# Key heads 4 to 7 placed by DMA, and layer norms expressed through centred weights, diagonal matrices and a scaling after the product

**Profile.** One profiled execution on the slowest core, in us unless ns is written; L12 is line 12 of the kernel. 1 busy time (PEld: TensorE's weight loads), 2 busy tenths in 40 slices (PEclk: granted clock), 3 DMA queues, 4 the chain that ended last, 5 costly groups with the idle time before them and its releaser, 6 DMA issues.

```text
span 233.9 us, 4615 instructions
## 1 busy us (share of the span) xinstructions
PE 224.8 (96%) x1494; PEld 173.6 (74%) x1494; DVE 202.8 (87%) x508; ACT 168.1 (72%) x498; POOL 91.3 (39%) x163
## 2 busy tenths in 40 slices
PE   7999898899999999999999999999999999999995
PEld 2797576567776677676866678888888888888885
DVE  3679888986998989999898878999999994999886
ACT  2267355799869987899979999567558766666660
POOL 6200215648895867276834849923000000000000
PEclk9999999999999999999999999999999999999999
DMA  6920000000320300020000313321110004322001
GB/s 178 355 70 4 0 0 0 1 3 0 98 85 3 92 0 3 0 92 1 3 0 4 90 28 127 121 48 45 45 46 0 3 0 149 123 68 69 0 3 45
DMA packets 9463, 11.71 MB, mean 50 GB/s; under 512 B 720, under 2 KB 6096, under 8 KB 9312
## 3 DMA queue, kind: packets, MB, share of 16 engines
q1 hardware_dynamic: 9008, 11.16, 15.1%
q10 hardware_dynamic: 432, 0.27, 0.4%
HBM read 10.87 MB, written 0.56 MB: 49 GB/s over the span
## 4 chain that ended last, share of the span: by engine, by line
PE 80%; DVE 8%; ACT 7%; issue 2%; DMA 1%; POOL 0%; SPq 0%; ACTq 0%; DVEq 0%
PE bank L960 7%; PE bank L936 7%; PE bank L1048 6%; PE bank L1051 6%; PE bank L1036 6%; PE bank L1049 6%; PE bank L1038 6%; PE bank L1037 6%; PE bank L985 5%; PE bank L894 3%; ACT early_prob L589 3%; PE bank L905 3%; PE bank L942 2%; PE bank L1093 2%; ACT probT L545 2%
## 5 line engine op out<-in xcount | busy, mean ns | idle before, releaser
L619 ACT ACTIVATE hb<-bank,pk 128x512 f32<-128x512 f32 x64 | 43.0, 702 | 21.2 <-PE bank L1038 21.0
L1526 DVE TENSOR_TENSOR hlo<-hb,hhi 128x512 fp32r<-128x512 f32 x64 | 45.1, 727 | 3.4 <-ACT hhi L622 2.3
L589 ACT ACTIVATE prob<-bank,negmax 128x192 f32<-128x192 f32 (+1 forms) x64 | 29.2, 497 | 5.1 <-DVE negmax L1476 5.0
L1476 DVE TENSOR_REDUCE negmax<-bank 128x2 f32<-128x384 f32 (+2 forms) x48 | 29.5, 634 | 3.1 <-PE bank L942 2.9
L435 POOL TENSOR_TENSOR w_lo<-w_raw,w_hi 128x256 fp32r<-128x256 f32 x32 | 25.3, 790 | 2.6
L1048 PE MATMUL bank<-hhi,w_hi 128*128 128x512 f32 (+2 forms) x68 | 25.9, 381 | 0.0
L1051 PE MATMUL bank<-hlo,w_hi 128*128 128x512 f32 (+2 forms) x68 | 25.8, 379 | 0.0
L1049 PE MATMUL bank<-hhi,w_lo 128*128 128x512 f32 (+2 forms) x68 | 25.8, 379 | 0.0
L1036 PE MATMUL bank<-xhi,w_hi 128*128 128x512 f32 x64 | 25.4, 396 | 0.0
L545 ACT ACTIVATE probT<-bank 128x512 f32<-128x512 f32 x38 | 22.9, 640 | 3.4 <-PE bank L960 1.8
L1038 PE MATMUL bank<-xhi,w_lo 128*128 128x512 f32 x64 | 25.0, 390 | 0.0
(11 more groups left out here) (160 smaller groups left out, 525.9 us busy)
## 6 DMA issues: line engine op xcount, KB each, us to landing
w_raw<-w SPq DMA_DIRECT2D x16, 256.0 KB, 3.0
comb_b<-routes SPq DMA_DIRECT2D x16, 256.0 KB, 3.2
pk<-packed SPq DMA_DIRECT2D x1, 1280.0 KB, 8.6
pk<-packed SPq DMA_DIRECT2D x1, 560.0 KB, 5.6
xs<-x SPq DMA_DIRECT2D x3, 128.0 KB, 2.9
out<-acc SPq DMA_DIRECT2D x3, 128.0 KB, 1.7
xs<-x ACTq DMA_DIRECT2D x1, 128.0 KB, 3.1
pk<-packed ACTq DMA_DIRECT2D x1, 68.0 KB, 2.5
```

What stands on the lines that cost most here:

```text
L589: last = nc.scalar.activation(prob_of(n, u)[:, of], lane[n][u % 2][:, of], ACT.Exp, bias=negmax[n][:, unit_query(u), h:h + 1], accum_out=s ...
L619: nc.scalar.activation(hb[blk % 2][:, j, :], h_bank[j][:, :], ACT.Relu, bias=bias).then_inc(h_ready, 1)
L1476: V.tensor_reduce(negmax[n][:, unit_query(u), heads[0]:heads[-1] + 1], lane[n][u % 2][:, :].rearrange("q (h k) -> q h k", h=len(heads))[:, ...
L1526: V.tensor_tensor(hlo[blk % 2][:, j, :], hb[blk % 2][:, j, :], hhi[blk % 2][:, j, :].bitcast(F32), ALU.subtract).then_inc(hlo_ready, 1)
```

**Timings so far.**

- time, median of 3 runs: 235.51 us (235.11 to 235.87)
- profiled execution's own time: 235.9 us, span 233.9 us
- PE busy: 224.8 us, 96% of the span
- DVE busy: 202.8 us, 87%
- ACT busy: 168.1 us, 72%
- POOL busy: 91.3 us, 39%
- chain of waits by engine: PE 80%, DVE 8%, ACT 7%, issue 2%, DMA 1%
- granted TensorE clock: full in every slice

**Task.**

```python
def _ln_t(v, eps=1e-05):
    m = jnp.mean(v, axis=-1, keepdims=True)
    s = jnp.var(v, axis=-1, keepdims=True)
    return (v - m) / jnp.sqrt(s + eps)

t = _to_tokens(x)                                   # 4 x 256 x 128
t = t + _L2_attn_ref(_ln_t(t), Wq, Wk, Wv, Wo)      # 8 heads of 16, window of 64 keys
t = t + _L2_ffn_ref(_ln_t(t), weight, bias)         # y = h @ w_eff + bias, then clip and round to sevenths
t = t + _L3_attn_ref(_ln_t(t), W_K, W_Q, W_V, W_O)  # 8 heads of 16, causal
t = t + _L3_ffn_ref(_ln_t(t), W_router, W1, b1, W2, b2)   # top 2 of 8 experts

# _L2_ffn_ref: w_eff = (weight + (sign(weight - mean(weight)) - weight)) * mean(abs(weight))
```

**Modification.**

- Heads 4 to 7 of `kM` are zeroed once on POOL for each lane; then, in each pass, SP issues one SBUF to SBUF transfer a head (32 rows of 1 KB) from `k_parts`. The weights are laid out so that a head's rows are contiguous, and both halves of `k_parts` are written with one sign rule. The two heads of `kM` that remain besides those of unit 0 go to POOL, for even and odd images; DVE and ACT write two heads a call, once a pass.
- The mean is taken out in the weights: the weights of queries, keys, values, and the FFN's are multiplied once by a centring matrix on PE and copied back (ACT, DVE).
- Norms j = 0 of images 2 and 3 and j = 2 of all images: POOL writes a diagonal matrix of `rstd` into `ht`, and PE turns and scales in one matmul of `t` with it. Norms j = 1: `t` is turned as it is, and `rstd` is multiplied on the product, where the bias is added. Norms j = 0 of images 0 and 1 and j = 3 stay.
- Six idle matmuls behind `group_stats(1, 0)` give way to the centring products. In POOL's list `masked_keys(0, 2)` and `(0, 3)` stand two calls earlier, and the waits `after_norm` go, but for j = 3.

```diff
-    cq=256, ck=256, cv=128, co=128, causal0=64, causal1=128, headmask=8, router=8,
-    iota=8, b1=E * HC, b2=E,
+    cq=256, ck=256, cv=128, co=128, causal0=64, causal1=128, headmask=8, halves=2, router=8,
+    centre=128, iota=8, b1=E * HC, b2=E,
...
+        IS_LOW, SIGNED_SCALE = const("halves", 0, 1), const("halves", 1, 2)
...
+        FFN_WEIGHT_BESIDE = (0, 2)
+        NORMED_HERE = ((0, 0), (3, 0), (3, 1))
+        SCALED_IN_TURN = ((0, 1), (2, 0), (2, 1))
...
+            def load_next_weights(e):
+                sp.wait_ge(w_ready, PIECES * (e - 1))
+                load_weights(e)
+
+            def place_keys(a, n):
+
+                l = n % 2
+                sp.wait_ge(kM_zeroed[l], 1)
+                sp.wait_ge(k_parts_ready[l], passed(a, n) + 1)
+                for h in range(HG, HEADS):
+                    rows = slice(HP * (h % HG), HP * (h % HG) + HP)
+                    sp.dma_start(kM[l][rows, h, :].bitcast(F32), k_parts[l][rows, h // HG, :].bitcast(F32)
+                                 ).then_inc(kM2_ready[l], 16)
+
             load_weights(0)
             load_weights(1)
-            for e in range(2, E):
-
-                sp.wait_ge(w_ready, PIECES * (e - 1))
-                load_weights(e)
+            place_keys(0, 1)
+            place_keys(0, 0)
+            load_next_weights(2)
+            place_keys(0, 2)
+            place_keys(0, 3)
+            load_next_weights(3)
+            load_next_weights(4)
+            place_keys(1, 1)
+            place_keys(1, 0)
+            load_next_weights(5)
+            place_keys(1, 3)
+            place_keys(1, 2)
+            load_next_weights(6)
+            load_next_weights(7)
...
+            def zero_keys(l):
+
+                if l == 0:
+                    pool.wait_ge(s0_full, B)
+                G.memset(kM[l][:, HG:HEADS, :].bitcast(F32), 0.0).then_inc(kM_zeroed[l], 1)
+
+            zero_keys(1)
...
+            def scales(j, n):
+
+                pool.wait_ge(ln_rstd[n % 2], normed(j, n))
+                for i in range(TT):
+                    last = G.tensor_scalar(ht[n][:, i, :], ident, rstd[n][:, i:i + 1], 1.0, ALU.mult, ALU.mult)
+                last.then_inc(ln_diag[n % 2], 1)
...
-                for h in range(HG, HEADS):
-                    last = G.tensor_scalar(kM[n % 2][:, h, :], k_parts[n % 2][:, h // HG, :].bitcast(F32),
+                for h in unit_heads(n, 2):
+                    last = G.tensor_scalar(kM[n % 2][:, h, :], k_parts[n % 2][:, 0, :].bitcast(F32),
                                            const("headmask", h, h + 1), 1.0, ALU.mult, ALU.mult)
-                last.then_inc(kM2_ready[n % 2], 1)
+                last.then_inc(kM_more_ready[n % 2], 1)
...
-            after_norm(0, 3)
+            scales(0, 2)
+            scales(0, 3)
...
+            scales(2, 1)
             power(2, 0)
-            after_norm(2, 0)
-            after_norm(2, 1)
+            scales(2, 0)
...
+            def centred_weights():
+
+                act.wait_ge(centre_full, 1)
+                copy(pk[:, AT["aq"]:AT["av"]], two[0][0][:, :]).then_inc(centred, 1)
+                act.wait_ge(centre_full, 2)
+                copy(pk[:, AT["cq"]:AT["cv"]], two[1][0][:, :]).then_inc(centred, 1)
+                act.wait_ge(centre_full, 3)
+                copy(const("av"), two[3][1][:, 0:128])
+                copy(const("cv"), two[3][1][:, 128:256]).then_inc(centred, 1)
...
-                copy(q_hi[n % 2][:, :, :], lane[n][0][:, :].rearrange("r (g t) -> r g t", g=2), float(HD) ** -0.5
+                copy(q_hi[n % 2][:, :, :], lane[n][0][:, :].rearrange("r (g t) -> r g t", g=2), SIGNED_SCALE
                      ).then_inc(q_hi_ready[n % 2], 1)
 
-            def masked_keys(a, n, pair):
+            def masked_keys(a, n):
 
                 act.wait_ge(k_parts_ready[n % 2], passed(a, n) + 1)
-                for h in unit_heads(n, 2 * pair):
+                for h in unit_heads(n, 0):
...
-                pe.wait_ge(ln_h[n % 2], normed(j, n))
+                if j == 1:
+                    pe.wait_ge(t_ready[n % 2], passed(0, n) + 1)
+                elif (j, n // 2) in SCALED_IN_TURN:
+                    pe.wait_ge(ln_diag[n % 2], scaled(j, n))
+                else:
+                    pe.wait_ge(ln_h[n % 2], written(j, n))
...
-                    last = nc.tensor.transpose(norm_bank(j, n)[:, i * 128:(i + 1) * 128], ht[n][:, i, :], ident)
+                    dst = norm_bank(j, n)[:, i * 128:(i + 1) * 128]
+                    if j == 1:
+                        last = nc.tensor.transpose(dst, t[n][:, i, :], ident)
+                    elif (j, n // 2) in SCALED_IN_TURN:
+                        last = mm(dst, t[n][:, i, :], ht[n][:, i, :], start=True, stop=True)
+                    else:
+                        last = nc.tensor.transpose(dst, ht[n][:, i, :], ident)
...
-                                  w_eff[:, :], start=True, stop=True)
+                                  w_eff_centred[:, :], start=True, stop=True)
...
+            def centre_first():
+                pe.wait_ge(x1_ready, 1)
+                mm(two[0][0][:, :], const("centre"), pk[:, AT["aq"]:AT["av"]], start=True, stop=True
+                   ).then_inc(centre_full, 1)
...
+            def centre_rest():
+                pe.wait_ge(x1_ready, 2)
+                mm(two[1][0][:, :], const("centre"), pk[:, AT["cq"]:AT["cv"]], start=True, stop=True
+                   ).then_inc(centre_full, 1)
+                mm(two[3][1][:, 0:128], const("centre"), const("av"), start=True, stop=True)
+                mm(two[3][1][:, 128:256], const("centre"), const("cv"), start=True, stop=True
...
+                if (a, n) == FFN_WEIGHT_BESIDE:
+                    pe.wait_ge(w_eff_ready, 1)
+                    mm(lane[n][1][:, T:T + 128], const("centre"), w_eff[:, :], start=True, stop=True)
...
-                if u in (0, 1):
-
-                    pe.wait_ge(kM_ready[n % 2], 2 * passed(a, n) + u + 1)
+                if u == 0:
+                    pe.wait_ge(kM_ready[n % 2], passed(a, n) + 1)
+                if u == 1:
+
+                    pe.wait_ge(kM_more_ready[n % 2], passed(a, n) + 1)
                 if u == SECOND_HALF:
-                    pe.wait_ge(kM2_ready[n % 2], passed(a, n) + 1)
+                    pe.wait_ge(kM2_ready[n % 2], HG * 16 * (passed(a, n) + 1))
...
+            centre_first()
             group_stats(1, 0)
-            keep_clock(rest_a, 6)
+            centre_rest()
...
-                low = k_parts[n % 2][64:128, :, :]
-                V.tensor_tensor(low, lane[n][1][64:128, :].rearrange("r (g t) -> r g t", g=2), low.bitcast(F32),
-                                ALU.subtract).then_inc(k_parts_ready[n % 2], 1)
+                parts = k_parts[n % 2][:, :, :]
+                V.scalar_tensor_tensor(parts, lane[n][1][:, :].rearrange("r (g t) -> r g t", g=2), IS_LOW,
+                                       parts.bitcast(F32), ALU.mult, ALU.subtract).then_inc(k_parts_ready[n % 2], 1)
...
-                V.tensor_tensor(fy[n % 2][:, :, :], tiles(lane[n][2][:, T:2 * T]), tiles(const("fb")),
-                                ALU.add).then_inc(ffn_copied[n % 2], 1)
+                dve.wait_ge(ln_rstd[n % 2], normed(1, n))
+                for i in range(TT):
+                    last = V.scalar_tensor_tensor(
+                        fy[n % 2][:, i, :], lane[n][2][:, T + i * 128:T + (i + 1) * 128], rstd[n][:, i:i + 1],
+                        const("fb", i * 128, (i + 1) * 128), ALU.mult, ALU.add)
+                last.then_inc(ffn_copied[n % 2], 1)
...
-            masked_keys(0, 0, 0)
+            masked_keys(0, 0)
...
-            norm(0, 2)
-            norm(0, 3)
...
-            norm(1, 1)
-            norm(1, 0)
-            norm(2, 1)
-            norm(2, 0)
-            norm(1, 3)
-            norm(1, 2)
-            norm(2, 3)
-            norm(2, 2)
...
-        headmask=(ch[:, None] % 64 // HD == np.arange(HEADS)[None, :] % HG).astype(f32), router=a["L3_ffn_W_router"],
+        headmask=(ch[:, None] // HP == np.arange(HEADS)[None, :] % HG).astype(f32),
+        halves=np.stack([low, (2 * low - 1) * HD ** -0.5], axis=1).astype(f32), router=a["L3_ffn_W_router"],
+        centre=(np.eye(128) - 1.0 / C).astype(f32),
```

More of the change, by code:

```diff
@@ L105, in build @@
         w_eff = sb("w_eff", [128, 128])
+        w_eff_centred = sb("w_eff_centred", [128, 128])
         cmv = sb("cmv", [128, B, 2])
@@ L192, in build @@
         w_mean_read, w_eff_step = sem("w_mean_read"), sem("w_eff_step")
+        centre_full, centred, w_eff_centred_ready = (
+            sem(n) for n in ("centre_full", "centred", "w_eff_centred_ready"))
         cs_ready, gs_ready, ve_ready, rstd_ready, hn_ready = (
@@ L203, in build @@
             sem(n) for n in ("sq_full", "spad_ready", "spad2_ready", "conv_full", "conv_ready", "x2_ready", "tok_full"))
-        ln_ve, ln_rstd, ln_h, lnT_full, lnT_ready = (
```

(82 more changed lines are left out.)

**Forecast.** The prediction took no single engine as the bound in the passes: the chain mostly PE, with DVE and ACT taking over mid-pass. It summed 235.5 - 4.5 + 1.3 = 232.3 us, range 229.3 to 235.4.

**Effect.** New time over old: 1.010, so slower.

The changed kernel takes 237.79 us in the median (236.93 to 240.13, 19 runs), the kernel before 235.51 us (235.10 to 236.36): a ratio of 1.010, 95% interval 1.0079 to 1.012. The change makes the kernel slower by 1%. The profiled execution took 237.03 us with a span of 235.2 us, against 235.9 and 233.9.

What follows compares the result with a forecast made beforehand.

Steps and rivals of the forecast that it cites:

- The relief of DVE and ACT: In the four attention passes: a tenth less DVE load and a twentieth less ACT load, with shorter entries, gives about 4.5 us.
- the 15% of the chain: Share of the 233.9 us span where the chain of waits lies on DVE or ACT: 35 us, two thirds in the passes.
- every pass's entry shorter by a key masking: Entry of each attention pass: one masking of 0.84 us (DVE) or two of 0.50 us (ACT) less, within the 4.5 us.
- The diagonal products: On PE, twelve products in place of transposes cost 0.11 us more each, 1.3 us in all, counted in full.
- The centring products: On PE in the opening: they take the place of idle matmuls; no time was added for them.
- The transfers: Key transfers in each pass: a few us of latency, due only at the fourth unit, should stay hidden.
- the strongest way to be wrong: In the passes PE's throughput bounds, relief idles; 1.3 us extra and a late transfer or diagonal give 237 us; slower: 0.15.

**Why the prediction was wrong.**

The prediction was 232.3 us, range 229.3 to 235.4; measured were 237.79 us against 235.51 before. The main cause: the change adds about 2.5 us of TensorE work at points where the chain of waits lies on TensorE (0.87 us for a centring product ahead of the group statistics, 1.4 us for twelve diagonal products in place of transposes, 0.23 us for centring the FFN's weight), and what it takes from DVE and ACT gives back only 0.4 us. The first two were shown by taking each back alone; the 0.23 us is read off the two chains. The traces are 2.03 us apart from the opening on, the medians 2.3 us.

**The relief of DVE and ACT, put at 4.5 us, was the step that failed.** The prediction took the 15% of the chain that lay on DVE and ACT, two thirds of it in the passes, and let it shrink with the load of these engines, with every pass's entry shorter by a key masking; the 4.5 us were given as a whole and not added up. The loads did fall as forecast, by 2.1 to 2.6 us of DVE in each 25 us. But in the 50.4 us from 84.14 to 134.55 the kernel before, the one with keys placed by transfers and all norms kept, and the one with the diagonals replaced by plain transposes have 45.9, 45.1 and 43.1 us of DVE work and the same length within 0.03 us. DVE busy for 94% of these stretches was not the limit. The share of the chain was counted, but not which instructions made it up: of the twenty norm instructions and four key maskings taken from DVE and the eight key copies taken from ACT, one masking stood on it (44.31 us, 0.74 us long). The 21.0 us of DVE and ACT from 49 to 136 us were mostly exponentials, copies of probabilities, maxima and the FFN's rounding, and these stayed; from 98.60 to 107.56 us ACT was busy for the whole 8.96 us with such work, and for 8.98 us after the change. So the relief counts only at the entry of the first pass (0.38 us for one masking less). Another 0.30 us appears between 49 and 84 us when the keys are changed alone, where DVE's maxima and rounding had been on the chain, and is lost in the whole change; that DVE's later addition of the bias is what loses it is argued and not shown.

**The diagonal products, put at 1.3 us and counted in full, were right.** With plain transposes in their place, and all waits kept, the kernel took 235.90 us, and its trace was 1.37 us shorter, in just the three stretches with such turnings. The price could be read in the kernel before: two float32 products took 0.44 us, as long as four transposes. The median length of one instruction doesn't show it, 275 ns for those of the products against 273 ns for a transpose, since matmuls overlap and a float32 product is recorded as two. The Trainium skill (TensorE: Matmul & The Clock Gate, Part 4: PE-mode transpose) has about 275 ns for a transpose of 128x128 bf16 in a kernel; the trace has that length for float32, though four in a row take 0.44 us, 0.11 us each. The same page (Terms) calls the transpose mode four times faster for FP32; here the factor against a product is two, and the measurement decides.

**The centring products, said to take the place of idle matmuls, were missed by place.** Those idle matmuls stood behind the group statistics product, in time in which PE waited for DVE anyway. The first centring product was put ahead of it, 0.86 us on the chain. With it moved behind, the kernel took 237.08 us, and 0.69 us of the 0.87 were gone. The diff showed the order of these calls; the prediction counted work and not its place. The product for the FFN's weight, 0.23 us, was not counted at all.

**The transfers, forecast to stay hidden, did.** They land 1.9 us after issue, and the key part alone ran at 234.72 us, 0.3% under the kernel before. As the strongest way to be wrong the prediction named 237 us, by a TensorE that bounds the passes so that relief becomes idle time, with its extra 1.3 us and a late key transfer or POOL diagonal in each pass. Late transfers and diagonals were not the cause: PE waited for a diagonal by 0.3 us at most, and the cost went away with these waits kept. That relief becomes idle time was right, though not for TensorE's sake alone, as the ACT stretch shows; and part of what brought the time near 237 us, the centring ahead of the statistics, was in no forecast, so that the number came close partly by luck.

**What to carry to other kernels.**

Where an engine runs near 100% in a fixed order, price a change first by what it adds to that engine and where in its list; for the relief of the others, ask whether the instructions taken away stand on the chain themselves. One of those taken here did, and it gave most of what came back. An engine's share of the chain doesn't tell this; the list of its pieces by line does. Folding a scale into a transpose made it a float32 product here, twice the cost on the busiest engine, to save two cheap instructions on a less busy one. Setup products belong behind the product that somebody waits for.

**What the runs showed of the hardware.**

In the opening PE goes over from one pace to a second one, twice as fast, at a moment that differs between the traces. Below are the five idle bf16 matmuls of 512 columns after the first statistics, in the kernel before and then in the changed one, where nothing up to there differs in PE's list:

```profile
5.68 2.29 PE L1058 MATMUL bank<-idle_work 128*128 128x512 bf16 x5
```

```profile
5.53 1.24 PE L1152 MATMUL bank<-idle_work 128*128 128x512 bf16 x5
```

These are steps of 0.43 and 0.22 us, a factor of two, like the two clock levels of 1.2 and 2.4 GHz, while the granted clock of both stretches reads 1.00. Three other traces have 1.24 us there and that of the key part alone 1.93 us, between the two; the eight idle matmuls ahead of them take 3.33 to 3.60 us in all six. This is the likely source of the changed kernel's lead of 0.73 us in its profiled run (there PE even waits for constants until 8.06 us, while in the kernel before it works on without a gap), and the lead would have hidden a third of the loss from a comparison of the two spans.

Of the four kernels that centre the weights in the opening, 11 of 48 runs took about 2 us more than the rest; of the two with the idle matmuls there, 2 of 61. No trace of such a run was taken, and whether the missing idle matmuls cause it is open.
